# Picking table rows for graph attention: one-hots as the moving operand, table rows as the still one, and segment sums ahead of the next batch's scores

**Trace summary.** The page is one execution under the profiler, slowest core; times in us unless marked ns, Lnnn a source line. Parts: engine busy times, 40 slices in busy tenths (PEclk is TensorE's granted clock), DMA queues, the critical chain, the costliest instruction groups (busy, mean ns, idle before and its releaser), DMA issues.

```text
span 7013.1 us, 88194 instructions
## 1 busy us (share of the span) xinstructions
PE 5351.4 (76%) x33477; PEld 4172.3 (59%) x33477; DVE 5350.8 (76%) x7153; ACT 2114.9 (30%) x3524; POOL 3294.1 (47%) x3264
## 2 busy tenths in 40 slices
PE   6999979899899994577777777764477777777773
PEld 5999968788688863355545555542254555545452
DVE  7999987888783345787877878767587787878776
ACT  3555544545466542111111111112011111111121
POOL 1222100000000003777777777755777777777763
PEclk9999999999899997788888888876788888888886
DMA  3111134344546712445454454551344545454442
GB/s 120 74 65 72 65 124 130 112 134 121 150 136 146 142 38 53 101 112 127 116 124 123 116 127 112 127 125 37 85 119 121 126 114 127 113 127 118 121 121 81
DMA packets 907323, 770.88 MB, mean 110 GB/s; under 512 B 272398, under 2 KB 845042, under 8 KB 902705
## 3 DMA queue, kind: packets, MB, share of 16 engines
q1 hardware_dynamic: 802304, 541.38, 28.7%
q0 software_dynamic: 104656, 224.77, 13.6%
HBM read 419.71 MB, written 296.28 MB: 102 GB/s over the span
## 4 chain that ended last, share of the span: by engine, by line
POOL 43%; issue 14%; PE 4%; DVE 3%; DMA 1%; ACT 1%; SPq 0%; POOLq 0%; DVEq 0%; ACTq 0%
POOL arena L848 40%; POOL arena L856 2%; PE PS L1328 1%; POOL segment_terms L832 1%; PE PS L1407 1%; PE PS L1420 0%; PE PS L1466 0%; PE PS L1324 0%; DMA segment_sums<-arena 0%; POOL arena L837 0%; PE PS L1307 0%; DVE arena L2169 0%; DVE arena L2170 0%; DVE arena L2266 0%; DVE arena L2265 0%
## 5 line engine op out<-in xcount | busy, mean ns | idle before, releaser
L848 POOL DMA_INDIRECT arena<-table,arena x2934 | 2853.9, 973 | 894.2 <-issue 894.2
L2065 DVE TENSOR_TENSOR arena<-arena,PS 128x1568 bf16<-128x1568 bf16 x768 | 1319.5, 1778 | 3.3
L1196 PE MATMUL PS<-count_pieces,node_halves 128*128 128x512 f32 (+1 forms) x4704 | 1085.2, 388 | 72.2 <-DVE count_pieces L1800 36.0
L1051 ACT ACTIVATE arena<-PS 128x396 f32<-128x396 f32 (+1 forms) x1076 | 524.2, 490 | 2017.2 <-PE PS L1407 2011.9
L1420 PE MATMUL PS<-X,arena 128*128 128x396 bf16 x5952 | 1037.6, 331 | 0.0
L1196 PEld LDWEIGHTS PS<-count_pieces,node_halves 128*128 128x128 f32 x4704 | 857.9, 189 | 243.6 <-issue 39.4
L1407 PE MATMUL PS<-arena 128*128 128x132 f32 x6252 | 954.9, 320 | 17.3 <-ACT arena L1051 12.0
L1407 PEld LDWEIGHTS PS<-arena 128*128 128x128 f32 x6252 | 920.0, 228 | 58.9 <-ACT arena L1051 13.0
L1384 PE MATMUL PS<-ident,arena 128*32 128x128 f32 (+2 forms) x400 | 102.1, 409 | 1087.5 <-DMA arena<-table,arena 1086.1
L1135 PE MATMUL PS<-arena 128*128 128x49 bf16 x7936 | 804.7, 278 | 24.3 <-DVE arena L1638 22.3
L1420 PEld LDWEIGHTS PS<-X,arena 128*128 128x128 bf16 x5952 | 569.9, 97 | 418.4 <-issue 3.2
(11 more groups left out here) (373 smaller groups left out, 5027.5 us busy)
## 6 DMA issues: line engine op xcount, KB each, us to landing
segment_sums<-arena SPq DMA_DIRECT2D x96, 2176.0 KB, 10.8
arena<-counts SPq DMA_DIRECT2D x315, 448.0 KB, 3.5
counts<-arena SPq DMA_DIRECT2D x31, 1568.0 KB, 5.4
arena<-table,arena POOLq DMA_INDIRECT x2934
vec<-edge_rows SPq DMA_DIRECT2D x192, 64.0 KB
table<-arena SPq DMA_DIRECT2D x2, 3332.0 KB, 14.1
arena<-table SPq DMA_DIRECT2D x2, 3332.0 KB, 15.0
node_parts<-node_halves SPq DMA_DIRECT2D x1, 6272.0 KB, 20.7
```

Source lines behind the costliest of these rows:

```text
L848: g_.indirect_dma_start(out=ring[n % RING][:, i, :], out_offset=None, in_=table_d[j][:, :], in_offset=bass.IndirectOffsetOnAxis(ap=other[: ...
L1051: c_.activation(out_rows[:, g:g + width, 0:SW], PS[:, 4 + m % 2, 0:width * SW].rearrange("p (t f) -> p t f", f=SW), ACT.Copy)\
L1196: last = t_.matmul(PS[:, 2 + g % 2, 0:w].rearrange("p (u r) -> p u r", r=CK), X2[:, blk, t, :], PC[:, n % 3, 0:units(g), b, :], start=(blk ...
L2065: last = v_.tensor_tensor(spots[t][:, :, x:x + 32], block_no, block_at[:, t, x:x + 32].unsqueeze(1).broadcast_to([P, NB, 32]), ALU.is_equal)
```

**Starting point.**

| | before |
|---|---|
| median of three runs | 7018.76 us |
| profiled execution, its own time | 7015.22 us |
| its span | 7013.1 us |
| TensorE matmul busy | 5351.4 us (76%) |
| VectorE busy | 5350.8 us (76%) |
| ScalarE busy | 2114.9 us (30%) |
| pool engine busy | 3294.1 us (47%) |
| chain that ended last, pool engine | 43%, of it 40% on the gathers of line 848 |
| chain that ended last, "issue" | 14% |
| granted TensorE clock, mean | 0.885 |

**Task.**

```python
def _gat(x, src, dst, W, a_src, a_dst, b):            # H = 4 heads of FH = 32, N = 6250 nodes
    xw = (x @ W).reshape(n, H, FH)
    al_s = jnp.einsum('nhf,hf->nh', xw, a_src)
    al_d = jnp.einsum('nhf,hf->nh', xw, a_dst)
    e = jax.nn.leaky_relu(al_s[src] + al_d[dst], 0.2)
    m = jax.ops.segment_max(e, dst, num_segments=n)
    ee = jnp.exp(e - m[dst])
    den = jax.ops.segment_sum(ee, dst, num_segments=n)
    alpha = ee / den[dst]
    out = jax.ops.segment_sum(alpha[:, :, None] * xw[src], dst, num_segments=n)
    return out.reshape(n, H * FH) + b
...
    h = jax.nn.elu(_bn(_gat(h, src, dst, W1, a1_src, a1_dst, b1), g1, beta1))
    h = jax.nn.elu(_bn(_gat(h, src, dst, W2, a2_src, a2_dst, b2), g2, beta2))
...
h = jnp.maximum(_layernorm(x), 0.0); x = x + _L0_gnn_ref(h, edge_index, ...)   # graph convolution
h = jnp.maximum(_layernorm(x), 0.0); x = x + _L1_gnn_ref(h, src, dst, ...)     # sum of neighbours
h = jnp.maximum(_layernorm(x), 0.0); x = x + _L2_gnn_ref(h, src, dst, ...)     # gated unit
h = jnp.maximum(_layernorm(x), 0.0); x = x + _L3_gnn_ref(h, edge_index, ...)   # the two attention layers
```

**Patch.** The picks change roles on TensorE. For each block of nodes and each of the three parts, the part's 128 features are the still operand, and the one-hots of both picked tiles, 256 columns, move past them. All 147 matmuls add into one PSUM bank, so the parts are summed there. The result comes out with features on the partitions. ScalarE copies it to SBUF, TensorE turns it back with one matmul a tile against `back` (the identity beside a matrix that makes the four source terms out of the features), and ScalarE copies that to the ring buffer. VectorE makes the one-hots block by block with `tensor_scalar`, 49 instructions for both tiles, where it used eight `tensor_tensor`; the operand `block_at` moves from PSUM to SBUF and to bf16. TensorE sums the segments of batch n-1 ahead of turning the scores of batch n in every batch, and not in the last one alone. Two small loads (`a_col`) are added, and semaphores are merged.

```diff
-        spots = [AR(3136 * t, 3136).bitcast(bf16).rearrange("p (b e) -> p b e", e=P) for t in range(PICK)]
+        spots = AR(0, 6272).bitcast(bf16).rearrange("p (b e) -> p b e", e=PICK * P)
+        back = AR(39280, SW)
+        picked_f = AR(39416, PICK * P)
+        HB = -(-NB // 2)
+        SPOTTED = ((0, HB), (HB, NB))
...
-        block_no = AR(39280, 784).bitcast(bf16).rearrange("p (b e) -> p b e", e=32)
+        block_at = shift[:, :].bitcast(bf16)
...
+                def place_rows(j, k):
+
+                    i = picked_to(j, k) - 1
+                    n = BATCHES * j + k
+                    act.wait_ge(s["pick_used"], 2 * i + 2)
+                    need(act, "rows_back", i)
+                    c_.activation(picked_f, PS[:, 6, 0:PICK * P], ACT.Copy).then_inc(s["rows_turned"], 1)
+                    act.wait_ge(s["rows_back"], i + 1)
+                    if k >= RING:
+                        act.wait_ge(s["seg_sums"], groups_to(n - RING + 1))
+                    c_.activation(ring[n % RING][:, SIZES[k] - PICK:SIZES[k], 0:SW],
+                                  PS[:, 7, 0:PICK * SW].rearrange("p (t f) -> p t f", f=SW), ACT.Copy)\
+                      .then_inc(s["rows_picked"], 1)
...
+                    if k + 1 < BATCHES - 1:
+                        place_rows(j, k + 1)
...
+                need(pe, "rows_turned", i)
+                for x, (lo, hi) in enumerate(SPOTTED):
+                    pe.wait_ge(s["pick_hot"], 2 * i + x + 1)
+                    for b in range(lo, hi):
+                        for t in range(SPLIT):
+                            last = t_.matmul(PS[:, 6, 0:PICK * P], parts_of(b)[:, t, 0:D], spots[:, b, :],
+                                             start=(b == 0 and t == 0), stop=(b == NB - 1 and t == SPLIT - 1))
+                    last.then_inc(s["pick_used"], 1)
+                pe.wait_ge(s["rows_turned"], i + 1)
+                need(pe, "rows_picked", i)
                 for t in range(PICK):
-                    need(pe, "rows_picked", PICK * (i - 1) + t + 1 if i >= 1 else 0)
-                    pe.wait_ge(s["pick_hot"], PICK * i + t + 1)
-                    for b in range(NB):
-                        last = t_.matmul(PS[:, 6 + t, 0:SPLIT * SW], spots[t][:, b, :], parts_of(b).rearrange("p t f -> p (t f)"),
-                                         start=(b == 0), stop=(b == NB - 1))
-                    last.then_inc(s["pick_used"], 1)
+                    last = t_.matmul(PS[:, 7, t * SW:(t + 1) * SW], picked_f[:, t * P:(t + 1) * P], back, start=True, stop=True)
+                last.then_inc(s["rows_back"], 1)
...
-                    if k == BATCHES - 1:
+                    if k > 0:
                         segment_sums(n - 1)
                     turn_scores(n)
-                    if 0 < k < BATCHES - 1:
-                        segment_sums(n - 1)
                     turn_weights(n)
                     if k + 1 < BATCHES - 1:
                         pick_rows(j, k + 1)
...
-            def spot(j, k, t):
+            def spot(j, k, x):
 
                 i = picked_to(j, k) - 1
                 source = source_in[(i + 1) % 2]
-                if t == 0:
+                if x == 0:
                     dve.wait_ge(s[f"source_in{(i + 1) % 2}"], 16 * PICK * (i // 2 + 1))
-                    link(v_.scalar_tensor_tensor(block_at, source[:, :, P:2 * P], node_id[:, 0:1], source[:, :, 0:P],
-                                                 ALU.is_equal, ALU.mult))
-                need(dve, "pick_used", PICK * (i - 1) + t + 1 if i >= 1 else 0)
-                for x in range(0, P, 32):
-                    last = v_.tensor_tensor(spots[t][:, :, x:x + 32], block_no,
-                                            block_at[:, t, x:x + 32].unsqueeze(1).broadcast_to([P, NB, 32]), ALU.is_equal)
+                    link(v_.scalar_tensor_tensor(block_at.rearrange("p (t e) -> p t e", t=PICK), source[:, :, P:2 * P], node_id[:, 0:1],
+                                                 source[:, :, 0:P], ALU.is_equal, ALU.mult))
+                need(dve, "pick_used", 2 * (i - 1) + x + 1 if i >= 1 else 0)
+                for b in range(*SPOTTED[x]):
+                    last = v_.tensor_scalar(spots[:, b, :], block_at, float(b + 1), None, ALU.is_equal)
                 last.then_inc(s["pick_hot"], 1)
-
-            def place_rows(j, k, t):
-
-                i = picked_to(j, k) - 1
-                n = BATCHES * j + k
-                dve.wait_ge(s["pick_used"], PICK * i + t + 1)
-                if k >= RING:
-                    dve.wait_ge(s["seg_sums"], groups_to(n - RING + 1))
-                v_.tensor_reduce(ring[n % RING][:, SIZES[k] - PICK + t, 0:SW],
-                                 PS[:, 6 + t, 0:SPLIT * SW].rearrange("p (t f) -> p f t", f=SW), AX.X, ALU.add)\
-                  .then_inc(s["rows_picked"], 1)
...
+                link(v_.tensor_reduce(back[:, D:SW], ident[:, :].rearrange("p (h f) -> p h f", f=FH), AX.X, ALU.add))
+                link(v_.tensor_scalar(back[:, D:SW], back[:, D:SW], a_col[:, j:j + 1], None, ALU.mult))
+                for x in range(2):
+                    spot(j, 1, x)
...
                     weigh(n)
                     if k + 1 < BATCHES - 1:
-                        for t in range(PICK):
-                            place_rows(j, k + 1, t)
-                            if k + 2 < BATCHES - 1:
-                                spot(j, k + 2, t)
+                        if k + 2 < BATCHES - 1:
+                            for x in range(2):
+                                spot(j, k + 2, x)
```

More of the change, by code:

```diff
@@ L264, in gnn_kernel @@
         bias_idx = sb("bias_idx", [P, NB], u32)
+        a_col = sb("a_col", [P, 2], f32)
         sum_idx = sb("sum_idx", [P, RT], u32)
@@ L325, in gnn_kernel @@
         PSf = PS[:, :, :].rearrange("p b f -> p (b f)")
-        block_at = PS[:, 3, P:P + PICK * P].rearrange("p (t e) -> p t e", t=PICK)
         s = {}
         for name in ["edges_loaded", "vec_loaded", "x_loaded", "const_ready",
-                     "pad_ready", "pad_stored", "order_ready", "order_summed", "unsorted_known", "sign_ready",
+                     "pad_ready", "order_ready", "order_summed", "unsorted_known", "sign_ready",
                      "sort_io", "sort_chain", "listed", "chunk_loaded", "packed", "list_stored", "hist_src",
@@ L342, in gnn_kernel @@
                      "rows_in_2", "terms_in0", "terms_in1", "scores_turned", "scores_taken", "logits", "weights",
-                     "weights_turned", "tops_turned", "weights_in", "tops_in", "weighed", "hot_ready", "seg_sums", "sums_taken",
+                     "weights_turned", "weights_in", "tops_in", "weighed", "hot_ready", "seg_sums", "sums_taken",
                      "sums_stored0", "sums_stored1", "x_moved", "source_in0", "source_in1",
-                     "pick_hot", "pick_used", "rows_picked", "far_clear", "far_in0", "far_in1", "far_turned", "group_done", "far_back",
+                     "pick_hot", "pick_used", "rows_turned", "rows_back", "rows_picked", "far_clear", "far_in0", "far_in1", "far_turned", "group_done", "far_back",
                      "far_logit", "far_weight", "far_ready", "low_sums", "low_added", "top_logit", "top_weight",
@@ L356, in need @@
                 eng.wait_ge(s[name], value)
-        WEIGHTS = len(vec_names) + 6 + len(W_names) + 2 + len(vec_g_names) + len(W3_names) + len(logit_names)
+        WEIGHTS = len(vec_names) + 6 + len(W_names) + 2 + len(vec_g_names) + len(W3_names) + len(logit_names) + 2
         def units(g):
@@ L488, in _ @@
             sp.wait_ge(s["pad_ready"], 9)
-            sp.dma_start(key_d[E:KEYS].rearrange("(p j) -> p j", p=112), pad_k).then_inc(s["pad_stored"], 16)
-            sp.dma_start(src_d[E:KEYS].rearrange("(p j) -> p j", p=112), pad_s).then_inc(s["pad_stored"], 16)
+            sp.dma_start(key_d[E:KEYS].rearrange("(p j) -> p j", p=112), pad_k).then_inc(s["list_stored"], 16)
+            sp.dma_start(src_d[E:KEYS].rearrange("(p j) -> p j", p=112), pad_s).then_inc(s["list_stored"], 16)
             sp.dma_start(list_d[0:1, :], pad_row).then_inc(s["list_stored"], 16)
@@ L497, in _ @@
             sp.wait_ge(s["listed"], 1)
-            sp.wait_ge(s["pad_stored"], 32)
+            sp.wait_ge(s["list_stored"], 48)
             sp.dma_start(kchunk, key_d.rearrange("(q p e) -> p q e", p=P, e=P)).then_inc(s["chunk_loaded"], 16)
@@ L520, in _ @@
                 sp.dma_start(vec_g[:, n, :], a[name].partition_broadcast(P)).then_inc(s["vec_loaded"], 16)
+            for n in range(2):
+                sp.dma_start(a_col[:, n:n + 1], a[logit_names[2 * n]].rearrange("h (f o) -> (h f) o", o=1)).then_inc(s["vec_loaded"], 16)
             for n, name in enumerate(W3_names):
                 sp.dma_start(W3[:, n, 0:D], a[name]).then_inc(s["vec_loaded"], 16)
-            sp.wait_ge(s["list_stored"], 32)
+            sp.wait_ge(s["list_stored"], 64)
             for n, name in enumerate(logit_names):
@@ L603, in sources @@
```

(30 more changed lines are left out.)

**After the run.** Change in run time: +0.17%.

The changed kernel takes 7026.31 us (median of 28 runs, 7017.98 to 7038.02) against 7014.09 us for the kernel before on the same chips (28 runs, 7007.06 to 7026.5): ratio 1.0017, 95% interval 1.0011 to 1.0023. It is slower by some 12 us, less than 0.2%. The prediction was 7140 us.

The account below looks back on a forecast made before the run. The prediction took the pool engine's gathers to bound both attention layers, with other savings worth about 0. Longer gathers beside the new one-hots gave 7018.8 + 120 = about 7140 us, 8 times in 10 between 7000 and 7380 us.

Parts of the forecast that it names:

- What bounds it: Both attention layers: everything waits for the pool engine's gathers; work saved on TensorE and VectorE is worth about 0.
- the price of the new one-hots: Gathers beside the new SBUF-to-SBUF one-hots: each grows 0.14 to 0.28 us, 145 to 295 us over 96 batches.
- the listed length of 0.282 us: Nearest instruction to the new one-hots, 256 elements: less than one element a cycle would need, so a fast mode.
- the stated range: Whole kernel's time: 8 times in 10 between 7000 and 7380 us.
- The prediction's other side: Gathers undisturbed, each layer's start and tail shorter by some 10 us: 6998 us; faster by over 0.2% given 0.13.
- a gather of 1.57 us beside a scan: Kernel before: a gather grew from 0.94 to 1.57 us beside a scan with both operands in SBUF.

**Why the change made almost no difference, and why the prediction was wrong.**

Some words first. The leaky step and the second scan are two VectorE instructions of each batch's scoring chain (the slope of the scores, and the running maximum of each segment), in both kernels. A gather that nothing disturbs holds the pool engine for 0.944 us; "held-up time" is the sum of what longer gathers last beyond that.

**What bounds it: right.** The prediction said that in both attention layers everything waits for the pool engine's gathers, and that work taken off TensorE and VectorE is not on the path. VectorE's busy time fell by 681 us (5350.8 to 4669.5 us), and the time did not fall at all. The pool engine issued the same 2934 gathers, with 894.2 and 893.8 us of idle time before them. Eight kernels, these two and six variants, took 3660 to 3666 us from the first gather's start to the last one's, summed over the two layers, once the held-up time was taken off.

**The step that failed: the price of the new one-hots.** The prediction took the new one-hot instructions, which read and write SBUF in a fast mode, to lengthen each of 11 gathers a batch by 0.14 to 0.28 us, 145 to 295 us in all, and set 120 us, below its own lower end, into the sum. Measured, the 588 gathers of the profile that start while one of them is on exceed 0.944 us by 8.7 us in sum, 2.3 us of it in one single gather; for the 1074 that start beside the old one-hots it is 6.2 us. With the scans replaced and all the one-hots left in, the gathers' mean was 947 ns. The run of one-hots was also shorter than taken: 25 in 3.91 us, some 7.7 us a batch, against 13.8 us from the length of a single one. That distance, 0.156 us for 256 elements where the old one-hots took 1.78 us for 1568, is also what shows the faster mode; the listed length of 0.282 us, from which the prediction read it, does not, as 256 elements at the old one-hots' pace would take 0.29 us. The Trainium skill (SBUF — State Buffer, Who interferes with whom) says that a VectorE instruction in a two-port fast mode and the pool engine exclude each other, and that the one that issues first keeps the other out for its whole length. By that rule a gather that starts while a one-hot is on would wait for its end. In the changed kernel 33 of the 588 gathers were held at all, one of them for long (3.23 us); in a variant it was 15 gathers of 3.1 to 3.7 us, so that the effect exists and is rare.

That the measured time lies within the stated range is no merit of the sum. The prediction's other side, undisturbed gathers and some 10 us less at the start and tail of the layers (6998 us), was nearer in both its terms. What it missed is that the gathers were disturbed by something else.

**What the prediction left out: the scans move.** It quoted a gather of 1.57 us beside a scan, and used it only as a sign of what the one-hots would do. That row was the main cause itself. A gather that starts while VectorE is at a scan, at another instruction with two SBUF inputs or at a copy from SBUF to SBUF ends 0.76 us (scan) or 0.82 us (the others) after that instruction's end, unless it ends within 0.2 us of the gather's start. One that begins after the gather holds nothing. This cost 85 us in the kernel before, 70 us of it at instructions with two SBUF inputs, and how much it costs hangs on where they fall against the gathers' starts, 1.25 us apart. With the scans replaced by maxima that have one input in PSUM, no gather was held at the second one, though it lay in the same place in 88 of 100 batches, and the changed kernel took 6934.92 us, 1.1% less than the kernel before. The same section of the Trainium skill states that an instruction with two SBUF inputs contends with a pool instruction that reads SBUF; these runs agree, and add the moment at which it counts.

**Main cause of the outcome: two effects of nearly the same size that cancel.** The new picks alone, with TensorE's old order, made the kernel faster by 36 us: 6979.94 us, ratio 0.995 (0.9936 to 0.9963), held-up time 58 us where it was 85 us. The new order alone did nothing: 7016.21 us, ratio 1.0001 (0.9992 to 1.001). Both together are the changed kernel, 7026.31 us and 102 us of held-up time: the order takes 46 us back, but only beside the new picks. In the profiles the second scan is on just after a gather's start in 1 batch of 100 before, in 2 with the new picks alone, and in 80 with both, and costs 59.5 us there. Against that stand 27 us less at the leaky step, 10 us less at the first scan, and 13.3 us less outside the gathers (3265.0 to 3251.7 us). Of these 13.3 us, 4.3 us lie ahead of the first gather, which the eight profiles reach at 2793.7 to 2798.4 us, 2.2 us between the layers and 6.7 us behind the last gather. The new picks with the old order had none of them (3264.6 us); why the new order gives them was not tried.

**Why the order acts only with the new picks.** Before, VectorE was late with its heavy one-hots: it waited for turned scores 6 times, 40.1 us in all, and its chain began 2.94 us (median) after TensorE started to turn the scores, wherever VectorE had got to. With light one-hots it waits for them in every batch, and TensorE sets the place of the chain. The view of what waited for that step, in the changed kernel:

```profile
L1406 PE MATMUL PS<-ident,arena x400: 272/296/421, 2835.7 to 6840.6; 128*32 128x128 f32 x128, 128*19 128x128 f32 x3, 128*8 128x128 f32 x3
...
who waited for it (us, times):
  DVE arena L2055: 851.8, 98
```

And in the kernel with the new picks and the old order:

```profile
L1406 PE MATMUL PS<-ident,arena x400: 272/417/421, 2839.3 to 6806.7; 128*32 128x128 f32 x128, 128*19 128x128 f32 x3, 128*8 128x128 f32 x3
...
who waited for it (us, times):
  DVE arena L2057: 446.5, 100
```

The three numbers are the shortest, median and longest of one instruction in ns. In the old order TensorE waits for the batch's last rows, turns the scores 2.6 us (median) after that last gather's start, with matmuls of 417 ns, and VectorE's chain begins 1.14 us after that. In the new order two things shift.

First, TensorE has often just summed segments. Stretches of the changed kernel around two turnings, at 4067.52 and 4109.64 us; after the core's span the columns are TensorE, its weight loads, VectorE, ScalarE, pool, then granted clock, DMA share and GB/s:

```profile
4067.40:4068.20 0.80, 0.62 (x4) 0.35 (x4) 0.00 (x0) 0.00 (x0) 0.75 (x1) 1.00 0.39 90
4109.60:4110.70 1.10, 1.04 (x4) 0.43 (x4) 0.00 (x0) 0.00 (x0) 0.80 (x2) 0.50 1.18 308
```

The first turning came 1.16 us after TensorE's last work, at a granted clock of 1.00 (2.4 GHz), and its four matmuls took 0.62 us; the second came after 6.8 us of idle time, at 0.50 (1.2 GHz), and took 1.04 us. The median of the whole kernel is the fast one, and the chain begins 0.73 us (median) after the turning starts. So it began at 4068.25 us:

```profile
4069.78 1.21 DVE L2058 TENSOR_TENSOR_SCAN arena<-arena 32x512 f32<-32x512 f32 x1
4069.95 1.81 POOL L854 DMA_INDIRECT arena<-table,arena  x1 [0.30 <-issue]
```

The second scan starts 0.17 us ahead of the gather, which then lasts 1.81 us. With the new picks and the old order the scan mostly starts 1.09 us ahead of a gather, and ends 0.12 us after its start, too early to hold it.

Second, the turning itself starts 3.7 us (median, up to 6.4 us in nine batches of ten) after the last gather's start. The sums of the last batch are done earlier in the new order, and their store was issued at 4103.87 us, and DMA traffic is high as the last rows arrive. The changed kernel ahead of the turning at 4109.64 us:

```profile
4103.00:4106.00 3.00, 0.00 (x0) 0.00 (x0) 0.00 (x0) 0.24 (x1) 2.39 (x3) 1.00 0.56 142
4106.00:4109.00 3.00, 0.00 (x0) 0.00 (x0) 0.00 (x0) 0.00 (x0) 2.09 (x4) 0.68 1.04 305
```

And the kernel with the old order ahead of its turning at 4137.76 us:

```profile
4131.00:4134.00 3.00, 0.00 (x0) 0.00 (x0) 2.97 (x19) 0.00 (x0) 2.08 (x4) 0.76 0.20 46
4134.00:4137.00 3.00, 0.00 (x0) 0.00 (x0) 1.21 (x1) 0.00 (x0) 2.39 (x3) 0.50 0.30 68
```

305 GB/s against 68 while the rows are awaited. Over the whole changed kernel, DMA moved 54 GB/s (median) in the 2.6 us after the last gather's start in the 41 batches where the turning came within 2.7 us, and 191 GB/s in the 56 where it came after 3 us. Some of those 56 had only 60 GB/s, so that traffic is not the one reason for a late turning.

Both shifts are seen in the profiles, and either is enough. Of the changed kernel's turnings, 55 began within 0.25 us after a gather's start, as 96 do with the old order. After the 45 of them that took 0.62 us the second scan held a gather in 40 cases, after the 10 that took 1.04 us in none. Of the 29 that took 1.04 us and began at another point between two gathers, 26 were followed by a held one. That the place alone counts is borne out by moving the chain: with one more copy of 0.64 us ahead of the leaky step the scan left the gathers' starts (15 batches of 100, 7.4 us held up instead of 59.5 us), and with two copies, one gather's distance, it was back (94 batches, 58.4 us, 7068.79 us for the kernel). The kernel as a whole did not follow in the first case, 7020.27 us, since in the profiled execution 15 gathers of over 3 us beside the one-hots used up 36.4 us.

**What stays open.** The profile of the changed kernel explains 5.6 us of a measured 12 us. Executions of it spread over 20 us, and long gathers beside the one-hots, one in the profile, may make up the rest; a single trace cannot show it. What decides whether a gather slips in between one-hots or waits for the whole run is open too. So is why a copy that is only next in line holds a gather, and where the last 10 us of the picks' gain come from: the held-up time fell by 27 us, the median by 36 us, and the traced execution was 8 us slower than the median.

**What to carry to other kernels.**

When one engine issues without a pause and bounds a stage, look at the spread of its instruction lengths, not at their mean: the rows that are longer than the rest name what disturbs it, and here their sum, 85 us, was larger than all that moved. An edit on engines that are off the path can still move the time, by moving disturbing instructions against the bounding engine's rhythm; put one of the two inputs of such instructions into PSUM if there is room, instead of counting on where they fall (for a plain copy this was not tried). Measure two parts of a change apart as well as together: one was worth -36 us, the other nothing alone and +46 us beside the first.

**What the runs showed of the hardware.**

- A gather of 128 rows holds the pool engine for 0.944 us, with 0.305 us to the next. If a VectorE scan had begun 0.045 us or more ahead of its start and is on more than 0.19 us after it, the gather ends 0.76 us after the scan (up to 1.9 us in all); other instructions with two SBUF inputs (0.68 us leaky step) and a copy from SBUF to SBUF (0.60 us) do the same, with 0.82 us. One that begins after the gather's start costs nothing.
- Three maxima with one input in PSUM, on at the same moment in the changed kernel without scans, held no gather (0.961 us at most). In the kernels with one or two copies more, an addition with one input in PSUM held about 70 gathers (12 us); there a copy is next in line behind it.
- Forty-nine `tensor_scalar` of 256 bf16 elements, SBUF to SBUF, follow each other at 0.139 to 0.159 us, though each is listed with 0.256 us. Gathers beside them are hardly longer, except for a few that last as long as the whole run (3.1 to 3.7 us, once 6.77 us).
- Four fp32 turning matmuls took 0.62 us at a granted clock of 1.00 (2.4 GHz), 1.16 us after other TensorE work, and 1.04 us at 0.50 (1.2 GHz), after 6.8 us without work. Such a step of 0.4 us on an engine off the path decided whether a scan held a gather (40 of 45 turnings against none of 10).
